# Spreading a norm's row scale: one fp32 product, or two rounded products of split diagonals

### Which function is being tuned?

```python
x = x + _L0_ffn_ref(_L0_cond_ref(x, ...), ...)     # 8 gated experts
...
def _L1_ffn_ref(x, ...):                           # x = layer 1's conditioned input
    flat = x.reshape(b * s, d)
    mu = jnp.mean(flat, axis=-1, keepdims=True)
    var = jnp.mean((flat - mu) ** 2, axis=-1, keepdims=True)
    xn = (flat - mu) * jax.lax.rsqrt(var + 1e-05) * ln_scale + ln_bias
    x_attn = xn @ attn_w.T + attn_b + flat
    ...
    h = jax.nn.gelu(jnp.einsum('mend,edh->menh', xe, w1) + b1[None, :, None, :], approximate=False)
    eo = jnp.einsum('menh,ehd->mend', h, w2) + b2[None, :, None, :]
    ...
```

### What was edited?

The scale, multiplied by D = 256, is split into a rounded upper part (`rhi`) and a rest (`rlo`). VectorE writes each onto diagonals of its own, with rounded fp32r elements. TensorE adds up two fp32r products with `mean_r`, a matrix of 1/D, in place of one fp32 product with ones. A new semaphore, `rsplit`, orders the small steps on VectorE.

```diff
--- before.py
+++ after.py
@@ -156,7 +156,9 @@
         sq = sb("sq", [P, KD, N])
         var = sb("var", [P, TILES])
         rstd = sb("rstd", [P, TILES])
-        rdiag = sb("rdiag", [P, TILES, P])
+        rdiag = sb("rdiag", [P, 2, TILES, P], F32R)
+        rhi = sb("rhi", [P, TILES], F32R)
+        rlo = sb("rlo", [P, TILES])
         xn = cen
         xa = sq
         xa_part = sb("xa_part", [P, 2, KD, N], F32R)
@@ -220,6 +222,7 @@
         var_ready = sem("var_ready")
         rstd_ready = sem("rstd_ready")
         rdiag_ready = sem("rdiag_ready")
+        rsplit = sem("rsplit")
         xr_ready = sem("xr_ready")
         rb_done = sem("rb_done")
         xs_ready = sem("xs_ready")
@@ -696,8 +699,16 @@
                                             ALU.mult).then_inc(pr_ready, 1)
                 if j is not None:
                     dve.wait_ge(rstd_ready, j + 1)
-                    nc.vector.tensor_tensor(rdiag[:], ident[:, :].unsqueeze(1).to_broadcast([P, TILES, P]),
-                                            rstd[:, :].unsqueeze(2).to_broadcast([P, TILES, P]), ALU.mult).then_inc(rdiag_ready, 1)
+                    nc.vector.tensor_scalar(rstd[:], rstd[:], float(D), None, ALU.mult).then_inc(rsplit, 1)
+                    dve.wait_ge(rsplit, 3 * j + 1)
+                    nc.vector.tensor_copy(rhi[:], rstd[:]).then_inc(rsplit, 1)
+                    dve.wait_ge(rsplit, 3 * j + 2)
+                    nc.vector.tensor_tensor(rdiag[:, 0, :, :], ident[:, :].unsqueeze(1).to_broadcast([P, TILES, P]),
+                                            rhi[:, :].bitcast(F32).unsqueeze(2).to_broadcast([P, TILES, P]), ALU.mult).then_inc(rdiag_ready, 1)
+                    nc.vector.tensor_tensor(rlo[:], rstd[:], rhi[:].bitcast(F32), ALU.subtract).then_inc(rsplit, 1)
+                    dve.wait_ge(rsplit, 3 * j + 3)
+                    nc.vector.tensor_tensor(rdiag[:, 1, :, :], ident[:, :].unsqueeze(1).to_broadcast([P, TILES, P]),
+                                            rlo[:, :].unsqueeze(2).to_broadcast([P, TILES, P]), ALU.mult).then_inc(rdiag_ready, 1)
                 if n is not None:
                     mixed(3)
                 if j is not None:
@@ -902,8 +913,10 @@
                 if n is not None:
                     expert0(l, n, 2)
                 if j is not None:
-                    pe.wait_ge(rdiag_ready, j + 1)
-                    mm(bank[3][:], ones[:], all_of(rdiag), True, True).then_inc(rb_done, 1)
+                    for part in range(2):
+                        pe.wait_ge(rdiag_ready, 2 * j + part + 1)
+                        m = mm(bank[3][:], mean_r[:], all_of(rdiag[:, part, :, :]), part == 0, part == 1)
+                    m.then_inc(rb_done, 1)
                 if n is not None:
                     expert0(l, n, 3)
                 if l is not None:
```

### What did one profiled run look like?

One profiled execution on the slowest core, in us unless ns is written; L12 is line 12 of the kernel. 1 busy time (PEld: TensorE's weight loads), 2 busy tenths in 40 slices (PEclk: granted clock), 3 DMA queues, 4 the chain that ended last, 5 costly groups with the idle time before them and its releaser, 6 DMA issues. The chain is left out here.

```text
span 1353.6 us, 18826 instructions
## 1 busy us (share of the span) xinstructions
PE 1193.4 (88%) x6002; PEld 922.1 (68%) x6002; DVE 957.0 (71%) x1870; ACT 639.1 (47%) x1152; POOL 317.4 (23%) x280
## 2 busy tenths in 40 slices
PE   2889999999999999775488899999965999999995
PEld 2557777777767677553257778888964777878873
DVE  6867787868686867251868875555545789999875
ACT  2134444444445454432464455555643566656552
POOL 1130504040404131212134133333312111111000
PEclk9889999999999999877669999999986999999997
DMA  6121121212121202000221111110023222223100
GB/s 219 43 63 63 63 79 62 78 62 78 62 78 62 78 17 79 16 1 16 73 89 63 69 63 63 62 62 31 1 75 97 71 64 64 74 75 84 36 16 31
DMA packets 54823, 84.07 MB, mean 62 GB/s; under 512 B 12236, under 2 KB 45020, under 8 KB 50420
## 3 DMA queue, kind: packets, MB, share of 16 engines
q1 hardware_dynamic: 47840, 75.12, 17.7%
q10 hardware_dynamic: 6932, 8.30, 1.8%
HBM read 74.75 MB, written 8.65 MB: 62 GB/s over the span
## 5 line engine op out<-in xcount | busy, mean ns | idle before, releaser
L1491 DVE TENSOR_TENSOR hid_lo<-hid,hid_hi 128x512 fp32r<-128x512 f32 x128 | 93.9, 737 | 99.9 <-ACT hid_hi L1402 99.6
L1401 ACT ACTIVATE hid<-bank 128x512 f32<-128x512 f32 x128 | 76.4, 597 | 130.3 <-PE bank L1327 130.3
L1344 PE MATMUL bank<-w2hi,hid_hi 128*128 128x256 f32 x512 | 130.3, 287 | 4.3 <-ACT hid_hi L1402 4.3
L1986 PE MATMUL bank<-hc_part,taps 128*128 128x512 f32 x504 | 132.5, 407 | 0.0
L1344 PE MATMUL bank<-w2lo,hid_hi 128*128 128x256 f32 x512 | 128.8, 284 | 0.0
L421 ACT ACTIVATE hid<-bank 128x512 f32<-128x512 f32 x64 | 38.2, 596 | 166.5 <-PE bank L769 165.2
L769 PE MATMUL bank<-hg_part,wproj 128*128 128x512 f32 x384 | 111.1, 422 | 4.0 <-DVE hg_part L605 2.7
L1986 PEld LDWEIGHTS bank<-hc_part,taps 128*128 128x128 f32 x504 | 93.3, 190 | 23.3 <-issue 3.2
L1344 PEld LDWEIGHTS bank<-w2hi,hid_hi 128*128 128x128 f32 x512 | 98.2, 192 | 15.4 <-ACT hid_hi L1402 7.6
L769 PE MATMUL bank<-du_part,wfc 128*128 128x512 f32 x384 | 104.9, 414 | 0.6 <-DVE wfc L611 0.6
L769 PE MATMUL bank<-xa_part,w 128*128 128x512 f32 x384 | 101.0, 402 | 4.5 <-DVE xa_part L743 4.2
(11 more groups left out here) (261 smaller groups left out, 2637.1 us busy)
## 6 DMA issues: line engine op xcount, KB each, us to landing
w1raw<-in_L_ffn_w SPq DMA_DIRECT2D x8, 1024.0 KB, 4.8
w2raw<-in_L_ffn_w SPq DMA_DIRECT2D x8, 1024.0 KB, 4.8
w1e<-in_L_ffn_w SPq DMA_DIRECT2D x8, 1024.0 KB, 4.8
w2e<-in_L_ffn_w SPq DMA_DIRECT2D x8, 1024.0 KB, 4.8
places_b<-places SPq DMA_DIRECT2D x32, 256.0 KB, 4.8
xc<-in_xp SPq DMA_DIRECT2D x16, 258.0 KB, 4.0
xu<-in_xp SPq DMA_DIRECT2D x16, 256.0 KB, 3.3
xd<-in_xp SPq DMA_DIRECT2D x16, 256.0 KB, 3.5
```

The costliest lines, as they stand in the source:

```text
L1344: nc.tensor.matmul(sums_of(place, i), hid_hi[:, g % 2, i * P:(i + 1) * P], wpart[:, c, :], start=c == 0 and i % 2 == 0 and wpart is w2hi, ...
L1401: nc.scalar.activation(hid[:, g % 2, :], bank[g % 2][:], ACT.Gelu_apprx_tanh)
L1491: nc.vector.tensor_tensor(hid_lo[:, g % 2, :], hid[:, g % 2, :], hid_hi[:, g % 2, :].bitcast(F32), ALU.subtract).then_inc(lo_ready, 1)
L1986: return nc.tensor.matmul(out, lhsT, rhs, start=start, stop=stop)
```

### How fast was the old version?

| what | value |
|---|---|
| time, median of 3 runs | 1352.4 us (1347.86 to 1353.61) |
| the profiled execution's own time | 1355.39 us |
| its span | 1353.6 us |
| TensorE (PE) busy | 1193.4 us, 88% of the span |
| VectorE (DVE) busy | 957.0 us, 71% |
| 300 to 370 us: PE, DVE busy | 68.88 and 54.83 of 70 us |
| 300 to 370 us: granted TensorE clock | 1.00 |

### Did it help?

Change in run time: +0.51%.

With the change the kernel takes 1358.0 us in the median of 11 runs (1354.86 to 1359.68), and the kernel before, run beside it, 1350.69 us (1347.86 to 1353.61, 11 runs). The ratio is 1.0051, with a 95% interval of 1.0040 to 1.0061, that is 5.4 to 8.2 us more.

The account below looks back on a forecast made before the run. The prediction took VectorE to set the pace for 20 us after the scale is spread, with TensorE waiting. Seven pairs at 0.8 us add 5.6 us, the last pair nothing: 1357.8 us, range 1352.5 to 1362.0.

Parts of the forecast that it names:

- VectorE sets the pace for the 20 us behind the spreading: In layers 0 and 1, for 20 us after the scale is spread, VectorE runs almost without gap and TensorE waits for its splits.
- The change adds about 1.3 us to VectorE per pair: Ahead of expert 3's gating: a second diagonal, 0.61 us, and three four-column operations about 0.22 us apart, about 1.3 us together.
- A gap of 0.42 us ahead of the scaling: VectorE's wait for the fp32 product before line 706 absorbs part of the addition; that line starts 0.8 to 0.9 us later.
- The delay reaches TensorE at expert 4's split: Expert 4's gating and split come 0.8 us later, where TensorE already waits, so the delay enters its stream.
- TensorE's saved time, 0.5 us, is lost ahead of that wait: Two rounded products, about 2 x 0.26 us, replace one of 1.02 us; the saved 0.5 us falls before TensorE's wait.
- The last pair changes nothing: The last pair has no gating to delay; longer diagonal chain and cheaper product roughly cancel, so nothing is counted.
- Seven passes of 0.8 us give 5.6 us: The seven pairs with a successor each lose 0.8 us, 5.6 us in all.
- The way to the other side: VectorE catches up in later gaps and TensorE keeps its 0.5 us in all eight pairs, giving about 1348 us.

### Why was the prediction right in its mechanism, and which of its terms were off?

The main cause: the change makes VectorE's list longer by about 1.2 us per pair, at a place where VectorE and not TensorE sets the pace. About 0.5 us of it fit ahead of the scaling of `cen`, where VectorE had been waiting for TensorE's product, and about 0.7 us enter each pass. The loop takes 70.23 us a pass in place of 69.51 us. With VectorE's part alone, and the fp32 product kept, the pass took 70.22 us and the kernel 1358.01 us, ratio 1.0050 (1.0030 to 1.0069). With only the product made cheaper, it took 1347.43 us, ratio 0.9968 (0.9957 to 0.9980).

- **VectorE sets the pace for the 20 us behind the spreading, though TensorE is busier.** Right. TensorE was busy for 88% of the span and VectorE for 71%. One more diagonal that nobody reads, 0.61 us from issue to issue, made the pass 0.60 us longer. Some 22 us behind the reading of the variance (the operation that writes `var`, once per pair) TensorE still waited 0.28 us for VectorE, before and after. The Trainium skill ("Perfetto Trace Analysis", section "Identifying the Most-Contended Engine") looks for the bottleneck by occupancy, and says there that for TensorE the matmul busy share is not a good measure of how close it is to its peak, and that the busy share of its weight loads is one to use. The trace agrees: from 90 to 510 us of the kernel before, matmuls were busy for 98% of the time, weight loads for 72% and VectorE for 78%. Here the largest busy share, that of the matmuls, pointed at the wrong engine: cutting TensorE's product while adding to VectorE cost time.
- **The change adds about 1.3 us to VectorE per pair.** Nearly: 1.21 us, as the start of expert 3's gating moved from 1.89 to 3.10 us behind the reading of the variance. The second diagonal with its subtraction is about 0.8 us of it; without those two the gating moved by 0.41 us only. The Trainium skill ("VectorE: DVE Perf Modes", section "The TRN2 errata — SBUF-src ops pay a fixed extra latency per instruction") gives 691 ns for an fp32 tensor_tensor add of 512 columns. The trace agrees: each diagonal, a tensor_tensor product of that size, took 0.69 us, rounded output or not.
- **A gap of 0.42 us ahead of the scaling takes in part of it, leaving 0.8 to 0.9 us.** Right in kind, mis-sized: 0.72 us were left, as 1.21 us were added in place of 1.3 and 0.50 us taken in in place of 0.42. The gap was read as idle time between two records, but the next operation can start 0.08 us before the record of the last one ends: the split ahead of the scaling took 0.69 us, and with the change the scaling started 0.61 us behind its start. With the subtraction and the second diagonal left out the list grew by 0.41 us, the scaling started 0.09 us sooner than before, and the ratio was 1.0004 (0.9992 to 1.0016).
- **The delay reaches TensorE at expert 4's split, the operation that writes the lower part of its gated values.** Right. The loads of expert 4's lower half came 0.70 us later in the pass, idle for 0.93 us ahead of them (0.80 us before). The split takes 1.66 us there, against 0.69 us for expert 3, beside a subtraction of GpSimd (`xa_part` from `cen`) that begins 1.6 us ahead of it. The Trainium skill ("SBUF — State Buffer", section "Who interferes with whom") says that a VectorE instruction with two inputs in SBUF contends with a GpSimd instruction that reads SBUF; the split's duration fits that, but no run here took the GpSimd operation away.
- **TensorE's saved time, 0.5 us, is lost ahead of that wait.** Right, but 0.39 us were saved. The two rounded products took 0.63 us where the fp32 one took 1.02 us; the forecast of 0.52 us took for each of the two a sixth of the 1.56 us of six products in a row, but the first of a row takes longer: one rounded product alone took 0.40 us, and the second added 0.23 us. With the change TensorE stood idle for 0.41 and 0.37 us ahead of expert 3's products already, until VectorE had gated and rounded expert 3's values. The loads for these products came 4.30 us behind the reading in place of 4.38 us. Putting the fp32 product back left the pass at 70.22 us.
- **The last pair changes nothing, as the longer chain and the cheaper product cancel.** Right in the outcome, by luck in part: from the reading to the scaling 4.14 us before, 4.08 us after. By the prediction's own prices, 1.3 us added against 0.5 us saved, they would not cancel. The granted clock was 0.50 (1.2 GHz) there, and the fp32 product took 2.08 us in place of 1.02 us. With the product alone made cheaper the scaling of the last pair came 2.86 us behind the reading, 1.28 us sooner than before, and with VectorE's part alone 5.34 us, 1.20 us later; what followed the reading took 777.2 us even then (777.3 us before).
- **Seven passes of 0.8 us give 5.6 us.** Near in its sum: the passes grew by 5.3 us together in the two traces, by about 0.7 us each and the last of them by 1.0 us. The medians differ by 7.3 us (5.4 to 8.2 by the interval of the ratio). On the 1352.4 us of before, 5.6 us give 1358.0 us, where the forecast says 1357.8. That this meets the measured 1358.0 us so closely is luck in part: 1352.4 us was the median of three runs, and the kernel before took 1350.69 us in the median of 11.
- **The way to the other side, VectorE catching up and TensorE keeping its 0.5 us in all pairs.** It didn't come: that would have given about 1348 us.

What stays open is where the other 2 us or so lie, and whether they are there at all: the 5.3 us of the passes and the 0.2 us behind them already lie inside the interval. They aren't in the layers behind (777.3 and 777.5 us from the last reading to the end), nor due to the moved tiles (the kernel before with the change's tiles alone: ratio 0.9991, 0.9975 to 1.0007). The stretch ahead of the first reading took from 89.0 to 92.0 us in the seven traces of this study, so single traces differ there by more than what is sought. The last pass varies too. It took 67.6 us in the trace of before, where the granted clock was 0.50 (1.2 GHz) from 555.5 to 562.4 us, and 67.0 us in the trace of before with the change's tiles, where it was 0.50 only from 556.7 to 560.1 us. Against that second trace (483.8 us from the first reading to the last) the change adds 5.8 us.

### What carries over to other kernels?

Before moving work from one engine to another, ask which engine's waits end last in that stretch, not which is busiest in the whole: here 1.2 us given to VectorE (71% busy) cost 0.7 us a pass, and the 0.4 us taken from the busiest engine (TensorE, 88%) bought nothing beside it. Alone, a product cheaper by 0.6 us bought 0.5 us a pass, as VectorE waited for it, and no more. The gap of the receiving engine ahead of its next dependent operation is what it can take for free; what exceeds it passed into this loop almost one to one (0.61 us more on VectorE, 0.60 us more a pass). Such a gap is best measured from the starts of operations, as the records of two that follow each other can overlap (here by 0.08 us). Two rounded products were cheaper here than one fp32 product on TensorE, but the split that they need cost more on VectorE than the product saved. No run tried the split on an engine with more idle time.

### What did the runs show of the hardware that was not expected?

An fp32 product of 128 x 512 took 1.02 us where two rounded ones took 0.63 us and one 0.40 us in the same place, at a granted clock of 1.00, so that the second rounded product adds only about 0.23 us to the first. A dependent step of 128 x 4 on VectorE, with a wait on its own semaphore, cost about 0.2 us from issue to issue (301.00, 301.20, 301.41 us in the timeline of after): three such steps cost as much as a whole diagonal of 128 x 512, 0.61 us from issue to issue. The record of such a diagonal is 0.69 us long, so two that follow each other overlap by 0.08 us in the profile.
